# Prefix products of a mixture-of-experts routing moved ahead in TensorE's order, and a second bank for the shared network's output

## The edit

The two products are issued behind the first hidden product of the second chunk (n == KF, that is 4), the totals (`ones`) first. VectorE waits for the totals alone before its scan, and for `tri` only where it reads bank 6. The output of the shared network alternates between banks 5 and 0, so TensorE waits for the addition of two outputs ago. The addition that stood behind the scan is left out there: the one behind the block counts is now the first, the one behind `keep` the second, and the other six follow routing.

```diff
@@ -534,6 +534,9 @@
                         nc.vector.tensor_reduce(xl[:, (c - 1) * w:c * w], x.rearrange("p (m l) -> p m l", l=LM), X,
                                                 ALU.add).then_inc(xl_ready, 1)
 
+        def shared_bank(c):
+            return bank[(5, 0)[c % 2]]
+
         step = [0]
 
         @blk.vector
@@ -723,7 +726,7 @@
             def share():
                 c = shared[0]
                 dve.wait_ge(shy_ready, c + 1)
-                nc.vector.scalar_tensor_tensor(hT[:, c * CH:(c + 1) * CH], bank[5][:, :], bs2, hT[:, c * CH:(c + 1) * CH],
+                nc.vector.scalar_tensor_tensor(hT[:, c * CH:(c + 1) * CH], shared_bank(c), bs2, hT[:, c * CH:(c + 1) * CH],
                                                ALU.add, ALU.add).then_inc(shy_added, 1)
                 shared[0] += 1
 
@@ -754,7 +757,7 @@
             then(nc.vector.tensor_reduce(esum, ex3, X, ALU.add))
             then(nc.vector.reciprocal(ginv, esum))
 
-            dve.wait_ge(prefix_ready, 2)
+            dve.wait_ge(prefix_ready, 1)
             then(nc.vector.tensor_copy(sc_a, bank[7][:, :]))
             then(nc.vector.tensor_copy(tot, sc_a))
             src, dstb, w = sc_a, sc_b, BK * E
@@ -763,7 +766,6 @@
                 then(nc.vector.tensor_tensor(dstb[:, n * w:], src[:, n * w:], src[:, 0:(NT - n) * w], ALU.add))
                 src, dstb = dstb, src
             incl = src
-            share()
             total = incl[:, (NT - 1) * w:NT * w]
 
             cmp = ex[:, 0:160].rearrange("p (e j) -> p e j", j=CAP // P)
@@ -780,6 +782,7 @@
             share()
 
             then(nc.vector.tensor_tensor(incl, incl, tot, ALU.subtract))
+            dve.wait_ge(prefix_ready, 2)
             then(nc.vector.tensor_tensor(incl, incl, bank[6][:, :], ALU.add))
             then(nc.vector.tensor_tensor(incl, incl, oneh, ALU.mult))
             then(nc.vector.tensor_reduce(pos, incl.rearrange("p (g e) -> p g e", e=E), X, ALU.add))
@@ -1381,17 +1384,17 @@
                                          start=True, stop=True).then_inc(sh_mm, 1)
                         if c < NC // 2 and k % 2 == 1:
                             turn_tokens(2 * c + k // 2)
-                if c == 1:
-
-                    pe.wait_ge(oneh_ready, 1)
-                    nc.tensor.matmul(bank[6][:, :], tri, oneh, start=True, stop=True).then_inc(prefix_ready, 1)
-                    nc.tensor.matmul(bank[7][:, :], ones, oneh, start=True, stop=True).then_inc(prefix_ready, 1)
+                        if n == KF:
+
+                            pe.wait_ge(oneh_ready, 1)
+                            nc.tensor.matmul(bank[7][:, :], ones, oneh, start=True, stop=True).then_inc(prefix_ready, 1)
+                            nc.tensor.matmul(bank[6][:, :], tri, oneh, start=True, stop=True).then_inc(prefix_ready, 1)
                 if c > 0:
                     pe.wait_ge(sh_gelu, c * KF)
-                    if c >= 2:
-                        pe.wait_ge(shy_added, c - 1)
+                    if c >= 3:
+                        pe.wait_ge(shy_added, c - 2)
                     for k in range(KF):
-                        last = nc.tensor.matmul(bank[5][:, :], ws2[:, k, :], hs[:, (c - 1) % 2, k, :], start=(k == 0), stop=(k == KF - 1))
+                        last = nc.tensor.matmul(shared_bank(c - 1), ws2[:, k, :], hs[:, (c - 1) % 2, k, :], start=(k == 0), stop=(k == KF - 1))
                     last.then_inc(shy_ready, 1)
             pe.wait_ge(shy_added, NC)
 
```

## What the kernel has to compute

```python
def _bank_residual(x2, Wr, br, W1, b1, W2, b2):
    logits = x2 @ Wr + br
    probs = jax.nn.softmax(logits, axis=-1)
    expert = jnp.argmax(probs, axis=-1)
    gate = jnp.take_along_axis(probs, expert[:, None], axis=-1)[:, 0]
    oneh = jax.nn.one_hot(expert, e, dtype=x2.dtype)
    pos = (jnp.cumsum(oneh, axis=0) * oneh).sum(-1).astype(jnp.int32) - 1
    keep = pos < CAP
    slot = expert.astype(jnp.int32) * CAP + jnp.minimum(pos, CAP - 1)
    buf = jnp.zeros((e * CAP, d), x2.dtype).at[slot].add(jnp.where(keep[:, None], x2, 0.0))
    buf = buf.reshape(e, CAP, d)
    h = jax.nn.gelu(jnp.einsum('ecd,edf->ecf', buf, W1) + b1[:, None, :], approximate=False)
    out = jnp.einsum('ecf,efd->ecd', h, W2) + b2[:, None, :]
    return out.reshape(e * CAP, d)[slot] * (gate * keep.astype(x2.dtype))[:, None]
shared = jax.nn.gelu(x2 @ Ws1 + bs1, approximate=False) @ Ws2 + bs2
y = shared + _bank_residual(x2, ..._sp) + _bank_residual(x2, ..._fq)
h = h + y
```

## Where the time went without the edit

| | |
|---|---|
| time, median of 3 runs | 1814.26 us (1809.67 to 1818.24) |
| the profiled execution: time, span | 1812.71 us, 1810.8 us |
| TensorE busy | 1660.2 us, 92% |
| VectorE busy | 949.0 us, 52% |
| ScalarE busy | 821.3 us, 45% |
| GpSimd busy | 232.5 us, 13% |
| granted TensorE clock, mean | 0.954; 0.5 in two of 40 slices of the span |
| the chain that ended last | TensorE 79%, VectorE 8%, GpSimd 4%, issue 3%, ScalarE 3% |

### One profiled run, no edit

One profiled execution on the slowest core, in us unless ns is written; L12 is line 12 of the kernel. 1 busy time (PEld: TensorE's weight loads), 2 busy tenths in 40 slices (PEclk: granted clock), 3 DMA queues, 4 the chain that ended last, 5 costly groups with the idle time before them and its releaser, 6 DMA issues.

```text
span 1810.8 us, 28129 instructions
## 1 busy us (share of the span) xinstructions
PE 1660.2 (92%) x9260; PEld 891.3 (49%) x9261; DVE 949.0 (52%) x2016; ACT 821.3 (45%) x1726; POOL 232.5 (13%) x409
## 2 busy tenths in 40 slices
PE   6697879999699994799999999999879999999999
PEld 4655746565388882523333333333354444444443
DVE  6524477625144443597877778774233433434433
ACT  4243333334255541506666666667623334343343
POOL 0000000000750606521111111111100000000000
PEclk9899999999899995959999999999979999999999
DMA  6000000041132311331010000002022222113200
GB/s 219 2 2 1 7 1 1 1 167 55 60 93 60 103 55 47 111 107 36 19 33 23 32 24 29 26 2 94 1 58 39 52 53 52 18 34 52 53 6 6
DMA packets 67246, 83.03 MB, mean 46 GB/s; under 512 B 9517, under 2 KB 51762, under 8 KB 65978
## 3 DMA queue, kind: packets, MB, share of 16 engines
q1 hardware_dynamic: 63042, 73.22, 13.9%
q0 software_dynamic: 4096, 8.40, 1.6%
HBM read 58.19 MB, written 23.20 MB: 45 GB/s over the span
## 4 chain that ended last, share of the span: by engine, by line
PE 79%; DVE 8%; POOL 4%; issue 3%; ACT 3%; DMA 2%; SPq 0%; DVEq 0%; ACTq 0%; POOLq 0%
PE high L1515 9%; PE low L1587 9%; PE low L1596 6%; PE high L1596 6%; PE low L1480 6%; PE low L1413 5%; PE high L1422 5%; PE high L1496 4%; DVE arena_c L930 3%; PE high L1587 3%; PE high L1328 2%; PE high L1523 2%; PE low L1496 2%; POOL arena_c L1165 2%; POOL xbuf L1158 2%
## 5 line engine op out<-in xcount | busy, mean ns | idle before, releaser
L930 DVE TENSOR_REDUCE arena_c<-low 128x1 f32<-128x512 f32 (+3 forms) x640 | 348.0, 600 | 88.7 <-PE low L1480 69.2
L972 DVE TENSOR_TENSOR arena_b<-arena_b,arena_a 128x512 f32<-128x512 f32 x256 | 176.9, 692 | 279.1 <-ACT arena_b L1137 268.0
L1125 ACT ACTIVATE arena_c<-high 128x512 f32<-128x512 f32 (+3 forms) x426 | 211.8, 541 | 76.7 <-PE high L1496 76.4
L1480 PE MATMUL low<-arena_a 96*128 96x512 bf16 (+3 forms) x640 | 234.6, 377 | 9.9 <-DMA arena_a<-qk_parts 6.7
L1137 ACT ACTIVATE arena_b<-low,arena_b 128x512 f32<-128x512 f32 x192 | 131.7, 687 | 208.1 <-PE low L1587 208.1
L1587 PE MATMUL low<-xnT,arena_a 128*128 128x512 f32 x384 | 196.8, 595 | 0.8 <-DVE arena_c L964 0.8
L1515 PE MATMUL high<-arena_c,arena_b 128*32 128x512 f32 (+3 forms) x1280 | 189.7, 540 | 3.9 <-DVE arena_c L897 3.9
L1125 ACT ACTIVATE arena_c<-low 128x512 f32<-128x512 f32 x214 | 115.8, 541 | 86.4 <-PE low L1496 86.4
L1496 PE MATMUL high<-arena_a 99*128 99x512 bf16 (+3 forms) x426 | 146.6, 350 | 5.2 <-ACT arena_c L1125 5.2
L1480 PEld LDWEIGHTS low<-arena_a 96*128 96x128 bf16 x640 | 63.3, 99 | 162.2 <-DVE arena_c L930 116.1
L1087 ACT ACTIVATE arena_b<-low,arena_b 128x128 f32<-128x128 f32 x320 | 91.5, 368 | 111.4 <-PE low L1413 111.4
(11 more groups left out here) (267 smaller groups left out, 2283.7 us busy)
## 6 DMA issues: line engine op xcount, KB each, us to landing
arena_a<-leaf_rows SPq DMA_DIRECT2D x8, 2048.0 KB, 14.8
arena_a<-in_w SPq DMA_DIRECT2D x4, 2048.0 KB, 17.2
qk_parts<-arena_b SPq DMA_DIRECT2D x16, 384.0 KB, 3.4
arena_a<-qk_parts SPq DMA_DIRECT2D x32, 192.0 KB
xbuf<-arena_b SPq DMA_DIRECT2D x2, 2560.0 KB, 21.6
arena_b<-xbuf SPq DMA_DIRECT2D x80, 64.0 KB, 1.8
ybuf<-arena_b SPq DMA_DIRECT2D x80, 64.0 KB
arena_a<-qk_parts SPq DMA_DIRECT2D x32, 128.0 KB
```

The lines of the kernel that those rows point to most:

```text
L930: nc.vector.tensor_reduce(pm[:, v % 2, qt, s:s + 1], bank[n % SB][:, 0:w], X, ALU.max).then_inc(s1_read, 1)
L972: nc.vector.tensor_tensor(h, h, pbc[:, c % 2, k // KF, :], ALU.mult).then_inc(weighed, 1)
L1125: nc.scalar.activation(PT[n % WR][:, q0:CH], bank[SB + n % SB][:, q0:CH], ACT.Exp).then_inc(exp_done, 1)
L1480: last = nc.tensor.matmul(out[:, 0:w], QS[0:KS_ROWS, u % RING, qt * P:(qt + 1) * P], KS[0:KS_ROWS, u % RING, CH * s:CH * s + w], start=Tru ...
```

## Timing with the edit

New time over old: 0.9974, so close to no change.

| | before | after |
|---|---|---|
| time, median of 20 runs each | 1813.35 us (1808.56 to 1818.24) | 1807.88 us (1802.42 to 1817.63) |
| the profiled execution: time, span | 1812.71 us, 1810.8 us | 1806.65 us, 1804.8 us |
| granted TensorE clock, mean | 0.954 | 0.956 |

The ratio of the runs is 0.9974, with a 95% interval of 0.9962 to 0.9986: about 4.7 us faster (0.0026 x 1813), with 2.5 to 6.9 us inside the interval. It is not the quotient of the two medians, which lie 5.47 us apart (0.9970).

The account below looks back on a forecast made before the run. It took a serial chain of VectorE routing, GpSimd scatters and experts as the bound; routing ends 7.75 us earlier, the last token copy leaves 4.7 us at the scatter, everything behind shifts alike: 1809.5 us, range 1803.5 to 1815 us.

Parts of the forecast that it names:

- The start of the first scatter decides, and everything behind it shifts by the same 4.7 us: First scatter on GpSimd, 450.20 us before: its start is what the change can move; everything behind shifts 4.7 us.
- The totals are there at about 424.0 us, 4.3 us earlier: Prefix products on TensorE, moved behind the fifth hidden product: totals ready near 424.0 us, so VectorE's scan starts 4.3 us earlier.
- VectorE adds the second output and ends routing near 441.5 us instead of waiting for the third: VectorE's routing: second output added at 439.54 us, no wait for the third at 447.29 us, routing done 7.75 us earlier.
- The token copy holds the scatter, 4.7 us earlier: GpSimd also waits for ScalarE's last token copy, ending at 444.5 us; scatter starts near 445.5 us, 4.7 us earlier.
- The second bank for the shared output only removes a wait under the scatter: Shared network's output on TensorE: the second bank only removes a wait of TensorE under the scatter and adds nothing.
- The slower side: TensorE's clock: half of one more 45 us slice at 0.5 adds about 11 us, 1821 us; 0.03 slower by over 0.5%.

## Looking back

### Why the prediction was right, and which part of the change made it so

**The main cause.** VectorE's routing chain contained three additions of the shared network's output, and the third could not be done before TensorE had finished the third output; VectorE waited 2.30 us for it, and whatever is saved ahead of an addition only lengthens the wait there. With one addition left out, the chain ends behind the second output, and routing is done 7.75 us earlier (26.85 instead of 34.60 us from the first hidden product of the shared network). The scatter that opens the experts' stage starts 4.71 us earlier, because GpSimd then waits for the last token copy, which ends at 29.86 us on the same count. The kernel took 0.9974 (0.9962 to 0.9986) of its time, about 4.7 us less. With the addition left out and the products in their old place (two banks for the shared output) the scatter started at 30.85 us, against 30.84 us with everything, and the ratio was 0.9976 (0.9961 to 0.9990). With the products moved up and one bank, leaving out the addition alone took the scatter from 35.55 to 30.85 us and the ratio from 0.9997 to 0.9975.

The prediction was 1809.5 us, 4.7 us less; the interval allows 2.5 to 6.9 us less, so that the timed 4.7 us agrees to a tenth is in part luck. What the traces bear out is the 4.71 us at the scatter.

Point by point:

- *The start of the first scatter decides, and everything behind it shifts by the same 4.7 us.* Right for the scatter, which moved by 4.71 us; behind it the shift grew. The first gather of results, 140 us later, came 5.37 us earlier and that of the second bank of experts 6.10 us. The prediction had no term for these 0.66 and 0.73 us: the first goes with an earlier return of TensorE's clock (last section), the second was not traced to anything.
- *The totals are there at about 424.0 us, 4.3 us earlier.* Right: the first copy of the totals moved from 13.71 to 9.40 us behind the first hidden product of the shared network, 4.31 us. But this has no share in the gain. With the products alone moved up, the scan started just as early, the scatter stayed at 35.55 us, and the ratio was 0.9997 (0.9986 to 1.0009): VectorE waited 2.87 us at the first addition and 5.48 us at the second. The prediction carried the earlier scan as a step of its sum without saying that the sum comes out the same without it. Its own rows would have shown that: with the old scan, routing ends some 2 us ahead of the token copy all the same (27.71 us measured).
- *VectorE adds the second output and ends routing near 441.5 us instead of waiting for the third.* Right: 26.85 us behind that first hidden product is what the prediction's figure amounts to (441.5 - 414.65), and 26.85 us was measured.
- *The token copy holds the scatter, 4.7 us earlier.* Right, and now tested. When each group of scatters waits only for its own tokens, the scatter starts 0.96 us behind routing, at 27.81 us from the same product: the 3.03 us that the token copy had hidden. The Trainium skill, "DMA: Bandwidth & Descriptors", section "Anatomy of one DMA — SWDGE (gpsimd) path", says that DMA engines do not wait on semaphores and that any such wait happens on the sequencer that issues the transfer. The trace agrees: only GpSimd's wait was moved here, and its first DMA instruction started 3.03 us earlier.
- *The second bank for the shared output only removes a wait under the scatter.* Right as far as the times tell: with one bank the ratio is 0.9975 (0.9962 to 0.9987), and the wait that comes back is 0.94 us, 31 us behind the start of the scatter.
- *The slower side: TensorE's clock meets the shifted phases less well, 1821 us.* It did not decide the outcome: in the two profiled executions the mean granted clock is 0.954 before and 0.956 after. Single executions do differ in it: 6 of the 20 runs after had a granted clock of 0.947 to 0.949 and took 1812.40 to 1817.63 us, the other 14 had 0.952 to 0.957 and took 1802.42 to 1810.49 us. The kernel before has such runs too (3 of 33 further runs, 0.948 to 0.950 and 1817.19 to 1820.17 us); whether the change makes them more frequent is open.

The profiled spans differ by 6.0 us, and by 6.7 us if counted from the first hidden product of the shared network, more than the 4.7 us of the timed ratio. Only 4.71 us of that is traced to the change; single executions of one kernel lie up to 15 us apart (1802.42 to 1817.63 us), so the rest is not explained from one pair of traces.

### What to carry to other kernels

When a chain waits several times for the same producer, follow it back from its last wait: here, moving up what lay ahead of that wait only made the waits longer, while taking the wait itself out of the chain moved the end. Then look at once for the next event that the consumer of the chain waits for. Here the chain's end moved by 7.75 us, but GpSimd also waited for the token copy, which left 4.7 us; the smaller of the two is the gain. A wait for all pieces at the start of a long series of transfers may be split into one wait for each piece, which moved the first scatter by another 3.03 us here.

### What the hardware showed that had not been expected

The experts' stage itself became a little shorter: from the first scatter to the first gather it took 140.85 us before and 140.19 us after. TensorE idles until the first tokens are back. The views are TensorE's timeline and the table of the stretch from 485 to 500 us (its columns: length, busy time of each engine with its instructions, granted clock, DMA share, GB/s).

The kernel before:

```profile
493.91 0.93 PE L1407 MATMUL low<-ident,arena_b 128*128 128x128 f32 x2 [13.91 <-DMA arena_b<-xbuf]
494.83 2.05 PE L1413 MATMUL low<-arena_b 128*128 128x128 f32 x8
...
485.00:500.00 15.00, 6.08 (x26) 5.56 (x27) 1.69 (x7) 2.29 (x8) 11.34 (x13) 0.50 0.22 72
```

The kernel after:

```profile
489.89 0.90 PE L1410 MATMUL low<-ident,arena_b 128*128 128x128 f32 x2 [10.36 <-DMA arena_b<-xbuf]
490.81 2.04 PE L1416 MATMUL low<-arena_b 128*128 128x128 f32 x8
...
494.35 1.06 PE L1425 MATMUL high<-arena_a,arena_b 128*128 x8
...
495.36 1.06 PE L1416 MATMUL low<-arena_b 128*128 128x128 f32 x8
...
485.00:500.00 15.00, 9.82 (x63) 8.81 (x63) 3.93 (x15) 4.56 (x16) 11.34 (x13) 0.70 0.28 87
```

In both, the first block's eight products take some 2.05 us at a granted clock of 0.50 (from 493 to 497 us before and from 490 to 493 us after), the lower of the two levels (1.2 GHz), and at 2.4 GHz the same eight products of a later block take 1.06 us. After an idle time of 10.36 us TensorE was back at the upper level some 3.5 us after the start of those products; before, with 13.91 us of idling, the granted clock was 0.50 for the whole of the stretch, so also 5.2 us after that start. The Trainium skill, "TensorE: Matmul & The Clock Gate", Part 1, says that the throttled state is the default and that activity releases it; the trace agrees, with 0.50 after the idle time in either kernel.

The traces of the four further kernels go the same way. With the products alone moved up, TensorE idled 13.83 us, its clock stayed at 0.50 for some 5.4 us from the start of those products, and from the first scatter to the first gather it took 141.03 us. In the other three it idled 10.40, 9.44 and 7.46 us (the addition left out with the products in their old place, one bank for the shared output, and the wait split by tokens), the clock stayed at 0.50 for some 3.4, 3.0 and 2.5 us, and the stretch took 140.04, 140.22 and 139.93 us. So all six kernels fall into two groups: with nearly 14 us of idling the stretch took 140.85 and 141.03 us, with 7 to 10 us of idling 139.93 to 140.22 us. The idle time was not varied by itself, and that it caused the earlier return is not shown.
